# Newton steps in a PSUM bank, and an output stage through PSUM

## What was changed

The scratch of the Newton step moves from SBUF (`qa`) to the part of the moments' bank that holds the variance. ScalarE's affine writes to W1 for the first half and W0 for the second, and both halves' affine and leaky now stand inside the same image's steps (12 and 15, before 13 and 0 of the next image). VectorE writes `(1 - SLOPE) * min(y, 0)` to SBUF and adds `y` to X; GpSimd subtracts the first from X. The waits for the two banks follow.

```diff
+        def spread_of(e):
+            return (W1, W0)[e]
...
-                pool.wait_ge(leaky_done, n + 1)
+                pool.wait_ge(leaky_done, 2 * (n + 1))
                 xv = X[:, place(b), half(e)]
-                pool.tensor_tensor(xv, xv, out_of(n), ALU.add).then_inc(residual_added, 1)
+                pool.tensor_tensor(xv, xv, out_of(n), ALU.subtract).then_inc(residual_added, 1)
...
                 act.wait_ge(output_centred, n + 1)
-                act.activation(out_of(n), fac_of(n), ACT.Identity, bias=lbc[:, :], scale=gcol[:, :]).then_inc(affine_done, 1)
+                if e:
+                    act.wait_ge(uTl_ready, 2 * min(b + 2, B - 1) + 2)
+                else:
+                    act.wait_ge(q_steps, 4 * (n + 2))
+                act.activation(spread_of(e), fac_of(n), ACT.Identity, bias=lbc[:, :], scale=gcol[:, :]).then_inc(affine_done, 1)
...
-                        if k == 0 and b >= 2:
-                            affine(b - 2, 1)
...
-                        if k == 13 and 1 <= b <= B:
+                        if k == 12 and 1 <= b <= B:
                             affine(b - 1, 0)
+                        if k == 15 and 1 <= b <= B:
+                            affine(b - 1, 1)
...
                 w = (W0, W1)[e]
+                v = w[:, QH:2 * QH]
                 dve.wait_ge(q_roots, 2 * n + 2)
-                dve.scalar_tensor_tensor(out=qa, in0=w[:, QH:2 * QH], scalar=-0.5, in1=y, op0=ALU.mult,
+                dve.scalar_tensor_tensor(out=v, in0=v, scalar=-0.5, in1=y, op0=ALU.mult,
                                          op1=ALU.mult).then_inc(q_steps, 1)
                 dve.wait_ge(q_steps, 4 * n + 1)
-                dve.tensor_tensor(qa, qa, y, ALU.mult).then_inc(q_steps, 1)
+                dve.tensor_tensor(v, v, y, ALU.mult).then_inc(q_steps, 1)
                 dve.wait_ge(q_steps, 4 * n + 2)
-                dve.scalar_tensor_tensor(out=y, in0=qa, scalar=1.5, in1=y, op0=ALU.add,
+                dve.scalar_tensor_tensor(out=y, in0=v, scalar=1.5, in1=y, op0=ALU.add,
                                          op1=ALU.mult).then_inc(q_steps, 1)
...
                 dve.wait_ge(affine_done, n + 1)
-                dve.scalar_tensor_tensor(out=out_of(n), in0=out_of(n), scalar=SLOPE, in1=out_of(n), op0=ALU.mult,
-                                         op1=ALU.max).then_inc(leaky_done, 1)
+
+                dve.tensor_scalar(out_of(n), spread_of(e), 0.0, 1.0 - SLOPE, ALU.min, ALU.mult).then_inc(leaky_done, 1)
+                xv = X[:, place(b), half(e)]
+                dve.tensor_tensor(xv, spread_of(e), xv, ALU.add).then_inc(leaky_done, 1)
...
-                        if k == 0 and b >= 2:
-                            leaky(b - 2, 1)
...
-                        if k == 13 and 1 <= b <= B:
+                        if k == 12 and 1 <= b <= B:
                             leaky(b - 1, 0)
+                        if k == 15 and 1 <= b <= B:
+                            leaky(b - 1, 1)
...
                     if b >= 3:
-                        pe.wait_ge(q_steps, 4 * (2 * (b - 3) + 1) + 4)
+                        pe.wait_ge(leaky_done, 2 * (2 * (b - 3) + 1))
...
                 if e == 0:
-                    pe.wait_ge(uTl_ready, 2 * min(b + 1, B - 1) + 2)
+                    if b:
+                        pe.wait_ge(leaky_done, 2 * n)
+                    else:
+                        pe.wait_ge(uTl_ready, 2 * (b + 1) + 2)
                 elif b + 2 < B:
                     pe.wait_ge(hf_ready, 2 * (b + 2) + 2)
-                elif b:
-                    pe.wait_ge(q_steps, 4 * (n - 2) + 4)
+                else:
+                    pe.wait_ge(leaky_done, 2 * (n - 2))
```

## The program it belongs to

```python
nf = x / jnp.maximum(nrm, L2_EPS)
A = jnp.einsum('bnc,cd,bmd->bnm', nf, adj_w, nf)
A = 5.0 * (A - jnp.max(A, axis=-1, keepdims=True))
A = jax.nn.softmax(A, axis=-1)
h = jnp.einsum('bmc,dc->bmd', x, affine_w) + affine_b
h = jnp.einsum('bnm,bmc->bnc', A, h)
mu = jnp.mean(h, axis=-1, keepdims=True)
var = jnp.mean(jnp.square(h - mu), axis=-1, keepdims=True)
h = (h - mu) / jnp.sqrt(var + LN_EPS) * ln_g + ln_b
h = jnp.where(h >= 0, h, NEG_SLOPE * h)
```

## The kernel as it stood

| | before |
|---|---|
| median of 3 runs | 1169.07 us (1166.94 to 1171.18) |
| profiled execution, its time / span | 1164.44 us / 1162.4 us |
| busy over the span: TensorE, VectorE, ScalarE, GpSimd | 1050.3, 935.0, 929.6, 573.4 us |
| busy from 700 to 1000 us: TensorE, VectorE, ScalarE, GpSimd | 295.09, 272.26, 258.57, 169.29 us, granted clock 1.00 |
| leaky step (L819), mean of 64 | 1572 ns |
| add of a PSUM and an SBUF operand in the first layer (L731), mean of 64 | 692 ns |
| the four small steps of the last half, after the last attention (L806, L809, L811, L814) | 0.29 us each |

### Profiler output for the unedited kernel

The page is one execution under the profiler, slowest core; times in us unless marked ns, Lnnn a source line. Parts: engine busy times, 40 slices in busy tenths (PEclk is TensorE's granted clock), DMA queues, the critical chain, the costliest instruction groups (busy, mean ns, idle before and its releaser), DMA issues.

```text
span 1162.4 us, 20953 instructions
## 1 busy us (share of the span) xinstructions
PE 1050.3 (90%) x7388; PEld 792.3 (68%) x7388; DVE 935.0 (80%) x1572; ACT 929.6 (80%) x1805; POOL 573.4 (49%) x395
## 2 busy tenths in 40 slices
PE   0199999659999999999999999999999999999992
PEld 0055555437777777777777777777777777777771
DVE  7823555677898988988799988989999989898873
ACT  0499999237888888888888888888888888888883
POOL 0045545312455555555555555565555555555534
PEclk9999999859999999999999999999999999999996
DMA  8889999610122222224322222222222222222222
GB/s 358 369 331 416 416 412 414 280 57 19 64 77 80 73 73 74 73 78 166 104 73 74 73 81 81 78 88 77 73 82 74 76 80 73 74 73 74 75 73 92
DMA packets 47355, 159.21 MB, mean 137 GB/s; under 512 B 5904, under 2 KB 6800, under 8 KB 37008
## 3 DMA queue, kind: packets, MB, share of 16 engines
q1 hardware_dynamic: 47248, 157.83, 36.2%
HBM read 137.50 MB, written 20.32 MB: 136 GB/s over the span
## 4 chain that ended last, share of the span: by engine, by line
PE 71%; DVE 15%; DMA 5%; ACT 3%; issue 3%; POOL 1%; SPq 0%; ACTq 0%; POOLq 0%; DVEq 0%
PE PS L1040 18%; PE PS L1042 17%; PE PS L1041 17%; PE PS L1058 5%; DMA Wt<-acc 5%; DVE st L636 4%; PE PS L1015 4%; DVE X L811 4%; PE PS L1005 3%; PE PS L1052 3%; DVE Pl L798 2%; PE PS L1026 2%; DVE X L809 2%; ACT PS L511 2%; PE PS L1046 2%
## 5 line engine op out<-in xcount | busy, mean ns | idle before, releaser
L798 DVE TENSOR_TENSOR Pl<-PS,Ph 128x512 fp32r<-128x512 f32 x512 | 339.5, 685 | 69.2 <-ACT PS L511 63.7
L511 ACT ACTIVATE PS<-PS 128x512 f32<-128x512 f32 x512 | 308.3, 603 | 12.1 <-PE PS L1042 8.9
L510 ACT ACTIVATE Ph<-PS 128x512 fp32r<-128x512 f32 x384 | 230.7, 601 | 104.5 <-PE PS L1042 100.2
L386 POOL TENSOR_TENSOR X<-X 128x512 f32<-128x512 f32 x64 | 85.2, 1331 | 350.3 <-DMA NU<-factor_rows 350.3
L1040 PE MATMUL PS<-Ph,hh 128*128 128x512 f32 x512 | 209.7, 410 | 1.5 <-DVE Pl L798 1.5
L1040 PE MATMUL PS<-uTh,nTh 128*128 128x512 f32 x512 | 200.7, 392 | 0.0
L1042 PE MATMUL PS<-uTh,nTl 128*128 128x512 f32 x512 | 200.3, 391 | 0.0
L1041 PE MATMUL PS<-Pl,hh 128*128 128x512 f32 x512 | 200.1, 391 | 0.0
L1041 PE MATMUL PS<-uTl,nTh 128*128 128x512 f32 x512 | 200.1, 391 | 0.0
L1042 PE MATMUL PS<-Ph,hl 128*128 128x512 f32 x512 | 199.9, 391 | 0.0
L360 POOL TENSOR_TENSOR LL<-LL 128x512 f32<-128x512 f32 x64 | 82.7, 1292 | 137.9 <-ACT LL L444 137.9
(11 more groups left out here) (106 smaller groups left out, 1784.4 us busy)
## 6 DMA issues: line engine op xcount, KB each, us to landing
Wt<-acc SPq DMA_DIRECT2D x64, 1024.0 KB, 7.4
X<-x SPq DMA_DIRECT2D x16, 1024.0 KB, 19.7
SQ<-norm_rows SPq DMA_DIRECT2D x32, 512.0 KB, 3.5
X<-factor_rows SPq DMA_DIRECT2D x64, 256.0 KB, 3.1
NU<-factor_rows SPq DMA_DIRECT2D x64, 256.0 KB, 3.6
out<-X SPq DMA_DIRECT2D x64, 256.0 KB, 2.0
out<-X SPq DMA_DIRECT2D x6, 512.0 KB, 4.7
X<-out SPq DMA_DIRECT2D x6, 512.0 KB, 6.5
```

The costliest lines, as they stand in the source:

```text
L386: pool.tensor_tensor(fac_of(n), out_of(n), fac_of(n), ALU.mult).then_inc(output_weighted, 1)
L510: act.activation(Ph[:, g % RING, :], sl, ACT.Exp, scale=SHARP)
L511: act.activation(sl, sl, ACT.Exp, scale=SHARP).then_inc(weights_ready, 1)
L798: dve.tensor_tensor(Pl[:, r, :], SL[r], Ph[:, r, :].bitcast(F32), ALU.subtract)\
```

## Forecast, written ahead of the run

The prediction took TensorE to bound the kernel, with VectorE's saving counting only where TensorE waits. Sum: 1169 - 12 (norms) - 1 (query remainder) + 0.6 (end), near 1156.5 us; range 1148 to 1167.

## On the chip

Change in run time: -1.6%.

| | before | after |
|---|---|---|
| median, measured side by side (4 runs each) | 1168.01 us (1166.75 to 1171.18) | 1149.70 us (1148.88 to 1150.49) |
| ratio | | 0.9839, 95% interval 0.9817 to 0.9862 |
| profiled execution: its time / span | 1164.44 / 1162.4 us | 1150.49 / 1148.4 us |
| busy from 700 to 1000 us: TensorE, VectorE, ScalarE, GpSimd | 295.09, 272.26, 258.57, 169.29 us | 300.00, 246.07, 262.21, 164.57 us |

The kernel is 18.3 us (1.6%) faster. The first fence is the view by stretches of the kernel after: the columns are the stretch, its length, then busy time of TensorE, its weight loads, VectorE, ScalarE and GpSimd, the granted clock, and the share and rate of the DMA engines.

What follows compares the result with a forecast made beforehand.

Steps and rivals of the forecast that it cites:

- TensorE sets the pace: From 700 to 1000 us TensorE is busy 98% of the time, so VectorE's saving counts only where TensorE waits.
- each of the four small steps of a half (the chain) would take 0.3 us: VectorE's small steps ahead of the norms: 0.3 us each with scratch in PSUM, the chain ending about 1 us earlier.
- the wait of 0.4 us at the norms: TensorE's wait for the first half's last small step, 10.0 us in 25 waits, goes: 30 images give 12 us.
- the waits for the query remainder: TensorE's waits for the query remainder, 2.7 us in the profile before, may shrink too: 1 us.
- the two waits, at the norms and at the query remainder, were separate terms: TensorE's waits at the norms and the query remainder were counted as separate gains, 12 us and 1 us.
- the end would lose 0.6 us: At the kernel's end, two operations against one on the last residual lose about 0.6 us.
- The rival, ScalarE held by GpSimd ahead of the earlier affine: Second half's affine: ScalarE stalls about 1.3 us an image, possibly costing 0.5, near 1184 us; chance of slower 0.08.

## Looking back

### Why the prediction was right, and where its sum was off

The main cause of the measured 18.3 us (1168.01 to 1149.70 us): the Newton steps of both halves no longer read two operands from SBUF while GpSimd is at work, so TensorE no longer waits for them. Moving that scratch to PSUM alone, with the old output stage, took 1150.14 us against 1168.72, ratio 0.9839, the same as the whole change. Leaving the scratch in SBUF and cutting three of the GpSimd operations beside the steps of both halves from 512 columns to 32 took 1148.24 us against 1166.69, ratio 0.9835. In the trace before, 73 of 102 middle steps (the second and third of the four small steps of a half) found GpSimd at work, and each ended 0.15 us behind it; after, none took more than 0.30 us.

- That TensorE sets the pace and VectorE's saving counts only where TensorE waits: this held. With the scratch alone moved, the leaky step kept its 1.5 us and the time was that of the full change.
- That each of the four small steps of a half (the chain) would take 0.3 us and the chain end about 1 us earlier: this held. They take 0.29 to 0.30 us, and the first half's chain lasts 1.27 us after 2.55 us.
- That the wait of 0.4 us at the norms (one group of matmuls of TensorE an image) would go and give 12 us: this held. The usual image went from 27.5 to 27.08 us, 0.42 us, over 30 images 12.6 us.
- That the waits for the query remainder (the lower part of the split queries, which VectorE writes right behind the second half's small steps) were worth 1 us: this term was mis-sized. In the profiled execution before, three waits of 0.91 us there made three images about 1.2 us longer each, 3.5 us together; a late norm group made a fourth 1.0 us longer. After, hardly any image differs (one of 26 took 27.36 us). The prediction took 1 us of the 2.7 us in TensorE's list of waits, and an image lost more than the list shows.
- Why the gain was larger than its sum: these two terms, 12.6 and 4.5 us, fit the attention of the two profiled executions, where the time from the first norm group to the last went from 840.2 to 823.0 us, 17.2 us less. The median gained 18.3 us, and the profiled execution before, 1164.44 us, lies 3.6 us below its median. That difference is for a good part not of the attention: this execution came to its first norm group at 233.71 us, those of the six other kernels at 235.05 to 236.27, through the layers ahead of the attention, which are the same in all. Whether slower executions also have more long images stays open, as no trace of one was taken.
- That the two waits, at the norms and at the query remainder, were separate terms: they are not. When the first half's chain ends sooner, its factors land sooner and GpSimd's scaling of that half's output starts sooner, on top of the second half's small steps. With the scratch in PSUM for the first half alone that scaling started 4.66 us after the norms instead of 5.57, the second half's chain lasted 2.51 us on average instead of 2.14, and the kernel took 1162.19 us, 6.5 us less instead of 12. With the scratch in SBUF and only the GpSimd operation beside the first half's third step cut, the second half's chain lasted 2.83 us and the kernel took 1168.32 us, no gain. The prediction did not see this; that its sum held is owed to the change, which moved the scratch of both halves.
- That the end would lose 0.6 us to the second operation of the leaky step: from the last affine to the last residual it is 2.19 us (1141.44 to 1143.63) after 1.81 us (1156.83 to 1158.64), a loss of 0.4 us.
- The rival, ScalarE held by GpSimd ahead of the earlier affine: after the change it waits there 2.2 us in five places from 400 to 1100 us, no more than before (3.4 us in five). With the new output stage but the scratch in SBUF it waits 20.9 us in 21, and the kernel takes 1189.98 us, close to the 1184 us that the prediction gave for this case. That is in part luck: where ScalarE did not wait for GpSimd, in five of 25 images, TensorE still waited 0.85 to 1.02 us at the norms, after 0.4 us before. What all 25 have is ScalarE's wait of 0.5 to 0.8 us for the values, which VectorE now makes behind the output stage; that this is the cause was not isolated. With the short steps the new output stage costs nothing, and it brings no gain of its own: 1149.70 us with it, 1150.14 without.

### What to carry to other kernels

Where VectorE and GpSimd work side by side, look at the shortest, the median and the longest time of a small instruction, not at its mean: 291, 1265 and 1391 ns for one and the same step, the third of the four before the change, say that it is held by something else. On a chain that the busiest engine waits for, one operand in PSUM can take such a step out of GpSimd's way at no cost in work. And do not price waits of one engine apart before asking what else the shorter chain sets off: here the first half's shorter chain alone let GpSimd's scaling start 0.6 to 0.9 us sooner, and GpSimd then held the second half's chain.

### What the runs showed of the hardware that was not expected

A two-operand SBUF step of VectorE that finds a GpSimd operation at work ends 0.15 us behind that operation's end, in all 73 cases of the steady part. One that starts 0.06 us behind GpSimd took 1.37 us instead of 0.29, one that starts 0.09 us ahead 0.29 us, and one that meets the last part of an operation 0.6 us. In the second half, where GpSimd waits for a transfer, what a step loses hangs on when it lands.
